# Visits of three value tiles in place of two, in six of the sixteen attention units

### What does this kernel compute?

```python
# x: (4, 256, 128), ctx: (4, 1601, 128), 16 heads of 8
Q, K, V = split_heads(layernorm(x) @ W_Q), split_heads(ctx @ W_K), split_heads(ctx @ W_V)
score = einsum('bhqd,bhkd->bhqk', Q, K) / sqrt(8)
score = where(mask == 0, -1e9, score)
attn = softmax(score, axis=-1)
out = einsum('bhqk,bhkd->bhqd', attn, V)        # the value product
x = x + tanh(g_xattn) * (merge_heads(out) @ W_T)
x = x + tanh(g_ffn) * moe(layernorm(x))         # 8 experts, top 2
```

### What was edited?

`visit(u)` says how many tiles a visit takes, and `value_tiles` at which slots visits are made. Visits become three tiles in units 5 to 7 and 9 to 11. Their slots are set by the last tile of the visit: tiles 0 to 2 at slot 9, 3 to 5 at 13, 6 to 8 at 21 and 9 to 11 at 25, and the last tile at slot 2 of the next unit as before. Units 4, 8, 12 and 13 keep visits of two, the rest visits of four, and the new formula gives these the slots that they had. `visit(16)` changes too, but unit 16 has no attention, and nothing follows from it. `NQ` is 4, `QH` is 4, `KT` is 13, `SLOTS` is 26 and `FIRST_SPARSE` is 13.

```diff
 def visit(u):
 
-    return 2 if NQ <= u <= FIRST_SPARSE else 4
+    return 2 if u % NQ == 0 and u >= NQ or u == FIRST_SPARSE else 3 if NQ < u < FIRST_SPARSE else 4
 
 
 def value_tiles(u, s):
@@
     for back in (1, 0):
         n = visit(u - back)
-        at = [n // 2 * QH * (t // n + 1) + 1 for t in range(KT - 1)] + [SLOTS + 2]
+        at = [QH * ((t // n * n + n - 1) // 2 + 1) + 1 for t in range(KT - 1)] + [SLOTS + 2]
         found = found + [(back, t) for t in range(KT) if at[t] == back * SLOTS + s]
     return found
```

### What did one profiled run look like?

The page is one execution under the profiler, slowest core; times in us unless marked ns, Lnnn a source line. Parts: engine busy times, 40 slices in busy tenths (PEclk is TensorE's granted clock), DMA queues, the critical chain, the costliest instruction groups (busy, mean ns, idle before and its releaser), DMA issues.

```text
span 441.6 us, 10135 instructions
## 1 busy us (share of the span) xinstructions
PE 411.9 (93%) x3747; PEld 238.3 (54%) x3747; DVE 322.5 (73%) x693; ACT 273.6 (62%) x575; POOL 120.3 (27%) x266
## 2 busy tenths in 40 slices
PE   7887999999999999999999999999988989999955
PEld 3426355545554555555555455555534666777745
DVE  3980778677677899888889988888986652535735
ACT  3303656676676777777777777777765656763223
POOL 4815653436342115000011500001151000000642
PEclk9998999999999999999999999999998999999989
DMA  8766935449557641504224150422432364462111
GB/s 289 168 159 125 221 113 119 167 97 332 146 160 254 167 89 34 99 6 96 66 47 90 34 100 7 94 57 53 91 92 69 92 184 113 144 187 80 43 31 47
DMA packets 31805, 50.35 MB, mean 114 GB/s; under 512 B 3612, under 2 KB 20188, under 8 KB 31756
## 3 DMA queue, kind: packets, MB, share of 16 engines
q1 hardware_dynamic: 29684, 47.53, 41.6%
q0 software_dynamic: 768, 1.57, 1.1%
q10 hardware_dynamic: 1304, 0.59, 0.5%
HBM read 36.00 MB, written 13.44 MB: 112 GB/s over the span
## 4 chain that ended last, share of the span: by engine, by line
PE 71%; DVE 11%; SPq 5%; issue 5%; DMA 3%; ACT 2%; POOL 2%; DVEq 0%; POOLq 0%
PE banks L1491 20%; PE banks L1466 19%; PE banks L1448 15%; DVE chunk_max L1065 4%; PE banks L1560 3%; DVE chunk_max L1047 3%; PE banks L1538 3%; PE banks L1334 3%; PE banks L1340 2%; PE banks L1568 2%; SPq L566 1%; PE banks L1548 1%; SPq L567 1%; DMA keys<-w 1%; SPq L488 1%
## 5 line engine op out<-in xcount | busy, mean ns | idle before, releaser
L1065 DVE TENSOR_REDUCE chunk_max<-banks 128x1 f32<-128x512 f32 (+1 forms) x390 | 239.7, 664 | 63.5 <-PE banks L1448 61.8
L910 ACT ACTIVATE probs<-banks 128x512 f32<-128x512 f32 x384 | 210.8, 601 | 77.8 <-PE banks L1466 76.7
L1466 PE MATMUL banks<-queries,keys 75*128 75x256 bf16 (+1 forms) x832 | 158.4, 274 | 2.1 <-ACT new_rows L894 0.7
L1448 PE MATMUL banks<-keys,queries 72*128 72x512 bf16 x480 | 144.9, 335 | 2.5 <-DVE chunk_max L1065 1.0
L1466 PEld LDWEIGHTS banks<-queries,keys 75*128 75x128 bf16 (+1 forms) x832 | 72.3, 100 | 74.1 <-issue 16.1
L1491 PE MATMUL banks<-probs,value_t 128*9 128x256 f32 x1536 | 98.4, 382 | 0.2 <-issue 0.2
L1491 PEld LDWEIGHTS banks<-probs,value_t 128*9 128x9 f32 x1536 | 34.8, 90 | 45.1 <-ACT probs L910 11.8
L1448 PEld LDWEIGHTS banks<-keys,queries 72*128 72x128 bf16 x480 | 42.3, 97 | 15.8 <-DVE chunk_max L1065 4.6
L651 POOL COPY value_t<-values 128x384 f32<-128x384 f32 x16 | 8.0, 503 | 113.9 <-PE banks L1491 110.5
L1249 DVE SCALAR_TENSOR_TENSOR late<-late,banks 128x256 f32<-128x256 f32 x35 | 14.6, 418 | 27.2 <-ACT late L934 26.5
L934 ACT ACTIVATE late<-banks 128x256 f32<-128x256 f32 x35 | 13.3, 383 | 26.4 <-PE banks L1560 9.6
(11 more groups left out here) (178 smaller groups left out, 355.6 us busy)
## 6 DMA issues: line engine op xcount, KB each, us to landing
keys<-k_parts SPq DMA_DIRECT2D x48, 300.2 KB
keys<-w SPq DMA_DIRECT2D x19, 384.0 KB, 3.2
slot_x<-ctx_in SPq DMA_DIRECT2D x5, 704.0 KB, 4.3
ctx_in<-ctxT SPq DMA_DIRECT2D x3, 800.5 KB, 11.0
k_parts<-split SPq DMA_DIRECT2D x6, 400.2 KB, 8.7
k_parts<-late SPq DMA_DIRECT2D x6, 400.2 KB, 6.9
queries<-q_parts SPq DMA_DIRECT2D x16, 144.0 KB
w<-w SPq DMA_DIRECT2D x1, 2048.0 KB, 12.2
```

What stands on the lines that cost most here:

```text
L910: nc.scalar.activation(probs[:, s % (HELD * QH), :], ring[ring_bank["scores", n]][:, :], ACT.Exp, scale=SCALE).then_inc(probs_ready, 1)
L1065: nc.vector.reduce_max(dst, src, axis=AX.X).then_inc(chunk_used, 1)
L1448: last = nc.tensor.matmul(dst[:, i * CW[c]:(i + 1) * CW[c]], queries[q][0:ROWS, j, t * P:(t + 1) * P], keys[q][0:ROWS, j, c * BANK:c * BAN ...
L1466: last = nc.tensor.matmul(dst, keys[q][0:KR, j, t * P:t * P + w], queries[q][0:KR, j, :], start=True, stop=not with_mask)
```

### How fast was the old version?

| what | value |
|---|---|
| time, median of 3 runs (lowest, highest) | 445.03 us (444.66, 445.26) |
| the profiled execution's own time, and its span | 443.72 us, 441.6 us |
| granted TensorE clock over the span | 0.984 |
| TensorE, VectorE, ScalarE busy over the span | 93%, 73%, 62% |
| chain that ended last | TensorE 71%, VectorE 11% |
| on that chain: value product L1491, scores L1466, chunks L1448 | 20%, 19%, 15% |
| 182 to 201 us, about unit 6: TensorE, VectorE, ScalarE busy | 19.00, 16.54, 14.13 us of 19.00 |
| the same stretch, granted clock | 1.00 |
| 120 to 163 us: waits of TensorE | one, 0.5 us, for a DMA |
| 163 to 298 us, units 5 to 11: waits of TensorE | two, 0.4 us |
| a slot with no visit in unit 6, from scores to scores | 0.44 us (0.22 and 0.22) |
| ScalarE, four exponentials back to back in unit 6 | 2.07 us |
| unit 6: last chunk issued, negated maxima ready, their transpose | 190.86, 193.80, 194.79 us |

### What was expected?

TensorE was taken to set the pace in units 5 to 7 and 9 to 11; 445.03 - 2.5 (fewer visits) + 2.4 (waits for VectorE) gave 445.0 us, range 443.2 to 446.6.

### What happened to the run time?

New time over old: 1.0232, so slower.

The kernel with visits of three takes 454.67 us (median of 10 runs, 453.1 to 457.62), the kernel before 444.85 us (10 runs, 442.91 to 446.0) beside it: a ratio of 1.0232, with a 95% interval of 1.02 to 1.0263. It is slower by about 10 us, where 445.0 us had been forecast. The profiled execution of the changed kernel took 448.27 us (443.72 before), and three more of its executions, not among the ten, 447.26, 451.22 and 452.93 us. Executions of one kernel spread by 10 us and more here with the granted clock that each got, the kernel before among them (443.3 to 455.35 us on one chip), so runs are compared side by side and by stretches of the trace.

A forecast was written before the change was run, and what follows sets the result against it.

The forecast's parts named there:

- The saving per visit: Units 5 to 7 and 9 to 11: two of six visits dropped save 0.41 us a unit, 2.5 us in all.
- The loss by the new spacing: In the same six units, TensorE waits for VectorE in longer stretches without visits: some 0.4 us a unit, 2.4 in all.
- the run of eight slots: Slots 14 to 21, without a visit: VectorE needs 0.61 us a chunk, TensorE 0.44; about 0.29 us lost a unit.
- the run over the unit's start: About seven slots without a visit across the start of each of the six units: 0.1 to 0.15 us lost.
- whether its operand would be ready: Transpose of the negated row maxima: comes about 3.4 us after the last chunk, its operand at 2.9; no cost given.
- six units taken as one: Saving and loss per unit, with TensorE's pace read in unit 6, applied to units 5 to 7 and 9 to 11.
- the saving is all on the chain: Units 5 to 7 and 9 to 11: all 2.5 us saved shorten the kernel, as TensorE never waits there.
- its way to the slower side: Ring stalls early, 0.7 us in the long run; units 5 and 9 lose more; six units give back 4.5: 447.0 us.

### Why was the prediction wrong?

**The main cause.** The kernel became slower because units 5 and 9 each lost 1.4 to 1.7 us: 19.22 and 19.55 us became 20.66 and 21.26. They alone of the six hold, in their first half, extra work of VectorE on the expert places and an indirect store issued by GpSimd, and the change took away the visit at slot 5 and set a longer one at slot 9 just there. With visits of three in those two units alone the kernel was slower by a ratio of 1.0116 (1.0041 to 1.0191); with them in the four others alone it was at 1.0028 (0.9988 to 1.0069). With the store left out of the two units and the ranks and places moved to slots where VectorE has time, they take 19.27 and 19.26 us. The profiles show 3.15 us of direct loss in the two units (1.44 + 1.71), about 1.7 of them before the visit at slot 9, where VectorE has the extra work, and 1.2 behind it, where the store is issued, and 0.5 us in the four others. The rest of the 10 us came with a lower granted clock, and what set that off is only in part known.

**The saving per visit was right.** The prediction put a visit of three at 0.98 + 0.43 us to the next scores and 0.41 us a unit as the gain of two visits fewer. A visit of three measured 1.41 us, from its start to the next scores.

**The loss by the new spacing was near in size, and in part by luck.** It was put at some 0.4 us a unit, all of it TensorE waiting for VectorE (0.29 in the run of eight slots, 0.1 to 0.15 in the run over the unit's start). Unit 6 went from 18.72 to 18.84 us; with 0.41 saved, 0.53 was given back: 0.15 in the run over the start, as forecast, and 0.38 between the visits at slots 13 and 21. Of these 0.38 the waits for VectorE are only 0.17. The other 0.21 are TensorE's own: the transpose of the negated row maxima at slot 17 stood behind a visit and cost 0.09 us there; with no visit at that slot it costs 0.30. The prediction had asked only whether its operand would be ready, and gave it no cost. A term too large and a term left out nearly made up for each other. Four units lost 0.12 to 0.13 us each, where nothing had been forecast.

**The step that failed: six units taken as one.** The sum took unit 6 as the pattern and multiplied by six. Units 5 and 9 had been 0.50 and 0.83 us longer than unit 6 before the change, and TensorE's own rows in them were not read. About 0.15 us of that are the matmuls that count the expert ranks. The rest stands between the visits at slots 9 and 13, 2.74 us apart in unit 6 but 3.06 in unit 5 and 3.43 in unit 9. By its place, while GpSimd issues the store, this is the store's stop, there already before the change; the kernel before was not run without the store. The sentence that the saving is all on the chain, since TensorE never waits there, did not hold in unit 9: the two waits of 0.4 us in all that the table of the kernel before lists are there.

**Two terms were mis-sized in units 5 and 9.** The first is the run over the unit's start, put at 0.1 to 0.15 us for every unit. Without the visit at slot 5 it lost 1.01 us in each of the two (5.14 us from the tail visit to the visit at slot 9, where 5.20 less the 1.07 of that visit would be 4.13), 0.86 more than in unit 6. TensorE waits 0.54 us at slot 7 for VectorE, which has the places to compute. With the store left out, moving the ranks and places to slots 11 to 13 took the units from 19.85 to 19.27 and 19.26 us. The prediction named this extra work only in its way to the slower side, at 447.0 us (which its own range to 446.6 left out), and not in the sum. The second is the store, which was in no term. Its stop grew from 0.32 to 0.81 us in unit 5 and from 0.69 to 1.41 in unit 9; with the store left out both units came to 19.85 us, shorter by just these 0.81 and 1.41. So by the times between visits the 3.15 us that the two units lost are about 1.7 in the run over the start (moving VectorE's work gives back 0.58 and 0.59 us of the two units' time), 1.2 in the longer stop at the store, and 0.24 that unit 6 would lose too.

**The clock was in no term either.** The ten timed executions of the changed kernel had a granted clock of 0.969 to 0.981 over the span, its profiled one 0.988 at 448.27 us. Executions at the same granted clock agree with the direct loss: at 0.988 the changed kernel took 447.26, 448.27 and 449.19 us, the kernel before 443.3 to 445.55 us on three chips. A second record of the changed kernel shows one fall: right behind the stop in unit 9 the granted clock is 0.50 for 3.4 us, and the unit takes 22.71 us instead of 21.26. Seven records have visits of three in units 5 and 9 with the store there, or a store at slot 19; of these, five have a stretch at half clock at or right behind one of these stops, though each record has a stop in both units; of the four others (the kernel before, whose stop was small, visits of three in units 6, 7, 10 and 11 alone, and the two without the store) none has one anywhere in units 5 to 11.

The Trainium skill, page "TensorE: Matmul & The Clock Gate", Part 1, says that the array's clock is set by how busy it has been lately and that the monitor runs free of the kernel's start, so that the same kernel differs from run to run; the two records of the changed kernel, with the same stop and only one fall, fit that.

That about 6 of the 10 us come from the clock is worked out (9.8 us between the medians, less 3.15 and 0.5 us that the profile shows in the six units), and that the stops brought it down is not shown. Where the clock fell in the timed executions is not recorded, and the last stretch of the profiled one, the expert layer, was 2.1 us longer than before as well, with one stretch of 6.8 us at half clock where the kernel before had one of 3.4. Besides, the kernel before had a granted clock of 0.981 or less in 14 of its 25 executions on another chip (446.85 to 455.35 us), though its own stops are the small ones above; there its median was 449.8 us and that of the changed kernel 453.19, only 3.4 us apart.

**What stays open.** The runs show that the indirect store delays what TensorE reports to the other engines, and not by which way. Nor is it shown why the same store adds 0.32 us to unit 5 of the kernel before, issued from slot 5 on, and stops TensorE for 2.01 us there at slot 19. And it is open what else brings the clock down.

### What carries over to other kernels?

Before a saving is multiplied by a number of stages, compare the stages' lengths in the trace: one that is half a microsecond longer than its neighbours holds something that the pattern stage does not, and the new spacing will meet it. A visit that looks like pure overhead may be the time in which a slower engine catches up, or the cover under which a small piece of work costs next to nothing; look at what else stands in just those slots. Five of the seven records with such stops have the clock at half at or behind one, so a change that trades even spacing for fewer switches is better priced with its longest stop, and with a range wide enough for the clock.

### What did the runs show of the hardware that was not expected?

- While GpSimd issues an indirect store of four parts (0.95 to 1.23 us each), TensorE's results reach the others late. With the store at slot 19, scores begun at 179.47 us were taken up by ScalarE at 182.17, 2.70 us later, against 0.43 us otherwise; the semaphore records of the same trace have no completion of scores, chunks or visits from 178.14 to 182.01 us and then eight within 0.32 us, though its rows between were begun at their usual distance. It happens with visits of two and of three, moves with the store, and is absent without it. The Trainium skill, page "DMA: Bandwidth & Descriptors", section "SWDGE vs HWDGE vs iDMA", says that for such transfers GpSimd computes the descriptors and appends them to rings kept in SBUF. Whether this is what holds TensorE up, no run here shows.
- At a stop of 2.01 us in a kernel that had kept TensorE busy, the granted clock was 0.50 for 17.1 us, and a visit of two tiles took 1.90 us instead of 1.05. With visits of three in unit 9 and the store at its old place, TensorE stops there for 0.6 to 0.7 and then 0.4 us; behind that the granted clock was 0.50 for 3.4 us in two records and 1.00 in a third. The length of a stop does not tell whether the clock falls: no fall followed one of 2.31 us in unit 5, with the store at slot 19 and the ranks at slot 11, though one of 1.94 us in unit 9 of the same record was followed by one.
